# Block-diagonal copies of x0: eight small DMAs a group in place of a masked product on GpSimd

## The chip, the cores and the metric

One core of one Trainium2 chip runs the whole kernel. The metric is the device time of one execution in microseconds (us), as the median over the runs. TensorE is called PE, its weight loads PEld, VectorE DVE, ScalarE ACT, GpSimd POOL, and SyncE, which here only issues DMAs, SP.

## The reference

A batch of 512 samples goes through 39 embedding tables (rows of 16 numbers), a compressed interaction network of three layers, and a small network with two hidden layers. Cut to what matters:

```
e  = stack([tbl_f[ids[:, f]] for f in range(39)])          # x0: 512 x 39 x 16
xk = e
for W in (f0, f1, f2):                                     # three layers of 128 maps
    z   = einsum('bfd,bgd->bfgd', e, xk)                   # all products of fields
    cur = einsum('bpd,pm->bmd', z, W);  outs.append(cur);  xk = cur
z = sum(concatenate(outs, axis=1), axis=-1)                # summed over d
h = relu(concatenate([z, dense_ctx]) @ W_top1 + b_top1)
y = relu(h @ W_top2 + b_top2) @ W_top3
```

Layer 3 is needed only as a sum over d. So the kernel first forms, for each sample, the products of x0 and x2 summed over d (the "gram"), and multiplies these by `f2` afterwards.

## The kernel before

**Tiles.** The batch is cut into 4 chunks of 128 samples, a chunk into 4 groups of 32 samples, a group into 4 tiles of 8 samples by 16 d, which is 128 positions. There are 16 groups and 64 tiles. The groups are numbered 0 to 15 over the whole run here, and tile i of a group is i = 0 to 3.

**Layer 2, the bulk of the work.** For each tile PE forms 39 fields times 128 maps in 10 bank groups of four fields, by three matmuls each (L415, L416, L417), into a ring of five PSUM banks. Each bank has to be multiplied by x0 of that position and summed over fields. ACT does this for six banks (`prod`, L570). DVE does it for four (`scaled`, L705) and adds up the products of ACT (`added`, L711). PE refills a bank when its reader is done. After the last addition POOL folds the two sums of a tile in three instructions (L305, L307, L312) into `x2`.

**The gram.** PE multiplies `x2` of a tile by `x0diag` of that tile (L395). `x0diag` holds x0 eight times, one copy for each sample of the tile, and in copy r only the 16 partitions of sample r are not zero. In this way one matmul sums over d for each sample apart. ACT copies the result out (L557).

**Slots.** PE does the smaller work once a tile, after bank group 8. In tile i = 1 this is the transposition of x0 of the next group (L370), the first six matmuls of layer 1 of the next group (L382, x6), and the gram of the tile before. In i = 2 it is the other eight matmuls of layer 1, in i = 0 and i = 3 the gram alone. Layer 3 of the chunk before (L447) is in tile i = 1 of groups 4, 8 and 12, with the hidden layers in the tiles after it.

**Layer 1.** SP spreads x0 of a group for layer 1: one DMA to memory (L211), four back (L215), three copies (L221), three for `factor` (L224), six for `pairs` (L228). After tile i = 0 DVE multiplies three of the seven `pairs` of the next group (L668) and POOL multiplies the other four (L284). SP spreads group g + 2 during group g.

**POOL's order.** After the fold of i = 0 come the four products L284. After the fold of i = 1 there are six gathers of table rows (L273), of i = 2 four instructions for `x0diag` (L294) and one gather, of i = 3 three gathers. The waits around `x0diag` are: POOL waits until ACT has copied x0 of that group to `x0pos` and until the gram products of the group two before are done, and PE waits on `diag_ready` before the first gram product of a group.

Of the kernel before, what the change touches and what calls it, by code (L numbers as in the profile page):

```python
# [5 lines left out]
B, F0, D, M = 512, 39, 16, 128  # L6
FP = F0 + 1
# [8 lines left out]
NG = CH // GB  # L16
TB = 128 // D
GT = GB // TB
TPC = NG * GT
# [31 lines left out]
L1_IN = {1: range(0, VPAIRS), 2: range(VPAIRS, NK)}  # L51
X0P_IN = 1
L1_OUT = 2
VPAIRS_IN, PPAIRS_IN, DIAG_IN = 0, 0, 2
GATHERS_IN = {1: range(0, 6), 2: range(6, 7), 3: range(7, FPL)}

L3_IN, MLP1_IN, MLP2_IN, MLP3_IN = 1, 2, 3, 4
# [3 lines left out]
def zero(c):  # L61
    return isinstance(c, int) and c == 0
# [13 lines left out]
def x0_use(c, g):  # L76
    if zero(c):
        return g
    return c * 8 + (-4, -3, 2, 3)[g]
# [18 lines left out]
def build(nc, t):  # L98
    fp32, fp32r, i32, u32 = mybir.dt.float32, mybir.dt.float32r, mybir.dt.int32, mybir.dt.uint32
    ALU, ACT, AX = mybir.AluOpType, mybir.ActivationFunctionType, mybir.AxisListType  # L100
    ctx = ExitStack()
    with ctx:
        def sb(name, shape, dt=fp32):
            return ctx.enter_context(nc.sbuf_tensor(name, shape, dt))

        def sem(name):
            return ctx.enter_context(nc.semaphore(name))
# [8 lines left out]
        x0pos = sb("x0pos", [128, 2, GT, FP])  # L116
        x0diag = sb("x0diag", [128, 2, GT, TB, FP])
# [25 lines left out]
        h2 = sb("h2", [128, 2, CH])  # L143
        y = sb("y", [1, B])
        ident = sb("ident", [128, 128])
        rowmask = sb("rowmask", [128, TB])

        ybank = [ctx.enter_context(nc.psum_tensor(f"ybank{i}", [128, 512], fp32)) for i in range(RING)]
        l1bank = ctx.enter_context(nc.psum_tensor("l1bank", [128, 512], fp32))
# [11 lines left out]
        const_step, pad_ready = sem("const_step"), sem("pad_ready")  # L161
        w1_step = sem("w1_step")
        vpairs_ready, ppairs_ready = sem("vpairs_ready"), sem("ppairs_ready")
        diag_ready = sem("diag_ready")
        w2h_ready, w2l_ready = sem("w2h_ready"), sem("w2l_ready")
        l1_full, l1_drained = sem("l1_full"), sem("l1_drained")
        x1h_ready, x1_ready = sem("x1h_ready"), sem("x1_ready")
# [5 lines left out]
        gram_ready, gram_drained = sem("gram_ready"), sem("gram_drained")  # L173
        aux_full, aux_drained = sem("aux_full"), sem("aux_drained")
        mlp1_full, mlp1_drained = sem("mlp1_full"), sem("mlp1_drained")
        out_done = sem("out_done")
        CONSTS = 6

        block = ctx.enter_context(nc.Block())

        def by_parity(c, g, each):

            return c * (NG // 2 * each) + (g // 2 + 1) * each
# [10 lines left out]
        def _(sp):  # L194
# [6 lines left out]
            def spread(c, g):  # L201
# [25 lines left out]
                for k in range(1, NK):  # L227
                    sp.dma_start(pairs[0:PAIR_ROWS[k], p, k, :],  # L228
                                 x0per[k:k + PAIR_ROWS[k], p, :, :].rearrange("p b d -> p (b d)")
                                 ).then_inc(shifted_in[p][k], 16)  # L230

            spread(0, 0)
            spread(0, 1)
            sp.dma_start(w3[:], t["f2"].rearrange("(f g) m -> g f m", g=M)).then_inc(w3_in, 16)
            sp.dma_start(wt1[:], t["wt1"][0:384, :].rearrange("(k p) n -> p k n", p=128)).then_inc(top_in, 16)
# [7 lines left out]
            def chunk(c, last):  # L243
                for g in range(NG):
                    if not (last and g + 2 >= NG):
                        spread(c, g + 2)

            for c in range(NCH):
                chunk(c, c == NCH - 1)
# [5 lines left out]
        def _(pool):  # L255
# [28 lines left out]
                    nc.gpsimd.tensor_tensor(pairs[0:n, p, k, :], pairs[0:n, p, k, :], factor[0:n, p, :],  # L284
                                            ALU.mult).then_inc(ppairs_ready, 1)

            def spread_x0(c, g):
                p = g % 2
                if not (zero(c) and g < 2):

                    pool.wait_ge(gram_ready, c * TPC + (g - 1) * GT)
                pool.wait_ge(aux_drained, (x0_use(c, g) if g < NG else x0_use(c + 1, g - NG)) + 1)
                for i in range(GT):
                    last = nc.gpsimd.tensor_tensor(  # L294
                        x0diag[:, p, i, :, :], x0pos[:, p, i, :].unsqueeze(1).broadcast_to([128, TB, FP]),
                        rowmask[:].unsqueeze(2).broadcast_to([128, TB, FP]), ALU.mult)
                last.then_inc(diag_ready, 1)

            def fold(c, tt):
                slot = tt % 2  # L300
                done = c * TPC + tt
# [7 lines left out]
                if not (zero(c) and tt < GT):  # L309
# [4 lines left out]

            pool.sem_inc(joined, 2)
            nc.gpsimd.memset(ident[:], 0.0).then_inc(const_step, 1)
            nc.gpsimd.memset(rowmask[:], 1.0).then_inc(const_step, 1)
            nc.gpsimd.memset(x0pos[:, :, :, F0:FP], 1.0).then_inc(const_step, 1)
            pool.wait_ge(const_step, 3)

            nc.gpsimd.affine_select(out=ident[:], in_=ident[:], compare_op=ALU.not_equal, fill=1.0, base=0,
                                    pattern=[[-1, 128]], channel_multiplier=1).then_inc(const_step, 1)

            nc.gpsimd.affine_select(out=rowmask[:], in_=rowmask[:], compare_op=ALU.is_ge, fill=0.0, base=0,
                                    pattern=[[-D, TB]], channel_multiplier=1).then_inc(const_step, 1)
            pool.wait_ge(const_step, 5)
            nc.gpsimd.affine_select(out=rowmask[:], in_=rowmask[:], compare_op=ALU.is_ge, fill=0.0, base=D - 1,
                                    pattern=[[D, TB]], channel_multiplier=-1).then_inc(const_step, 1)
            pool.wait_ge(ids_in, 32)
            number_rows(0, 0)  # L330
            number_rows(0, 1)
# [1 line left out]
            gather(0, 1, range(FPL))  # L333
            number_rows(0, 2)
            pool.wait_ge(const_step, CONSTS)
            spread_x0(0, 0)
            gather(0, 2, range(FPL))

            def chunk(c, last):
                for tt in range(TPC - 1 if last else TPC):  # L340
                    g, i = tt // GT, tt % GT
                    more = not (last and g + 1 >= NG)
                    ahead = not (last and g + 3 >= NG)
                    fold(c, tt)
                    if i == PPAIRS_IN and more:
                        multiply_pairs(c, g + 1)
                    if i == DIAG_IN and more:
                        spread_x0(c, g + 1)
                    if i in GATHERS_IN and ahead:
                        if 0 in GATHERS_IN[i]:  # L350
                            number_rows(c, g + 3)
                        gather(c, g + 3, GATHERS_IN[i])
# [5 lines left out]
        def _(pe):  # L358
# [28 lines left out]
            def gram_product(c, g, i):  # L387

                tt = g * GT + i
                if i == 0:  # L390
                    pe.wait_ge(diag_ready, c * NG + (g + 1))
                pe.wait_ge(x2_ready, c * TPC + (tt + 1))
                if not (zero(c) and tt == 0):
                    pe.wait_ge(gram_drained, c * TPC + tt)
                nc.tensor.matmul(gbank[:, 0:TB * FP], x2[:, i, :],  # L395
                                 x0diag[:, g % 2, i, :, :].rearrange("p r f -> p (r f)"),
                                 start=True, stop=True).then_inc(gram_ready, 1)
# [128 lines left out]
        def _(act):  # L526
# [10 lines left out]
            def x0_positions(c, g):  # L537
                p = g % 2
                use = x0_use(c, g) if g < NG else x0_use(c + 1, g - NG)
                if not (zero(c) and g < 2):  # L540

                    act.wait_ge(acc_step, c * (TPC * NSTEPS) + ((g - 1) * GT + 1) * NSTEPS)
                    act.wait_ge(diag_ready, c * NG + (g - 1))
                act.wait_ge(aux_full, use + 1)
                nc.scalar.copy(x0pos[:, p, :, 0:F0],
                               aux[:, 0:GT * FP].rearrange("p (t f) -> p t f", f=FP)[:, :, 0:F0]
                               ).then_inc(aux_drained, 1)
# [95 lines left out]
        def _(dve):  # L643
            dve.sem_inc(acc_step, NSTEPS)

            nc.vector.memset(rows[128 - GB:128, :, FPL - 1:FPL, :], 0.0).then_inc(pad_ready, 1)
            nc.vector.memset(w1t[0:F0, 0, :], 0.0).then_inc(w1_step, 1)
            dve.wait_ge(w1_step, 1)
            dve.wait_ge(w1_in, 16 * 3)
# [148 lines left out]
```

## Time and profile before

| | |
|---|---|
| median of 3 runs | 721.11 us (720.94 to 722.81) |
| the profiled execution | 723.65 us, of it span 721.8 us |
| PE busy | 655.2 us (91%) |
| DVE busy | 527.3 us (73%) |
| POOL busy | 512.7 us (71%) |
| ACT busy | 486.1 us (67%) |
| mean granted TensorE clock | 0.983 of full speed |

Busy PE includes matmuls that wait inside the array, so 91% says only that PE sets the pace most of the time. The time lies in the places where PE is idle or slow, and in what makes it so.

### The profile page before, as it was taken

The numbers are of one execution on the slowest core, as the hardware profiler recorded it, in microseconds if no ns is written. First come the engines' busy times: TensorE is split into PE (matmuls) and PEld (weight loads), VectorE is DVE, ScalarE is ACT, GpSimd is POOL, SyncE is SP. The second block draws the span as 40 slices with busy tenths as digits, with TensorE's granted clock in tenths as the row PEclk, the third lists the DMA queues.
The fourth block names the chain that finished last, engine by engine and source line by source line (L and its number), as shares of the span: only waits on it lengthen the run. The fifth ranks groups of instructions, "written<-read, shape, count | busy, mean of one in ns | idle before, by whom it ended". The sixth has DMA issues, their size and how long they took to land.

```text
span 721.8 us, 10763 instructions
## 1 busy us (share of the span) xinstructions
PE 655.2 (91%) x2866; PEld 491.7 (68%) x2866; DVE 527.3 (73%) x1309; ACT 486.1 (67%) x1672; POOL 512.7 (71%) x499
## 2 busy tenths in 40 slices
PE   0389999899989989999899998999899998999997
PEld 0146766576768776767677886766577876777877
DVE  1258887979793586979886388887969359797980
ACT  2127877678773676968685485877768367787971
POOL 5867898878892686888788476898868568365420
PEclk9989999999999999999999999999999999999999
DMA  7248422130303003031311303113130301200000
GB/s 195 48 107 255 102 63 92 22 93 11 103 11 99 4 12 101 3 79 35 81 32 21 93 2 84 29 21 92 22 92 7 104 4 22 89 1 0 2 1 1
DMA packets 52653, 40.28 MB, mean 56 GB/s; under 512 B 26808, under 2 KB 36870, under 8 KB 52593
## 3 DMA queue, kind: packets, MB, share of 16 engines
q1 hardware_dynamic: 42433, 35.76, 17.5%
q0 software_dynamic: 5120, 1.29, 1.6%
q10 hardware_dynamic: 5040, 2.56, 1.4%
q8 instruction: 23, 0.38, 0.2%
q14 instruction: 37, 0.30, 0.1%
HBM read 9.95 MB, written 1.31 MB: 16 GB/s over the span
## 4 chain that ended last, share of the span: by engine, by line
PE 64%; POOL 12%; DVE 12%; issue 5%; ACT 4%; DMA 2%; SPq 1%; DVEq 0%; POOLq 0%; ACTq 0%
PE ybank L415 13%; PE ybank L417 13%; PE ybank L416 13%; PE l1bank L382 12%; DVE scaled L705 6%; POOL rows L273 5%; PE aux L447 5%; PE gbank L395 4%; DVE pairs L668 4%; ACT prod L570 3%; POOL both L305 2%; DVE added L711 2%; POOL x0diag L294 2%; POOL both L307 2%; POOL x L312 1%
## 5 line engine op out<-in xcount | busy, mean ns | idle before, releaser
L570 ACT ACTIVATE prod<-ybank,x0pos 128x128 f32<-128x128 f32 x1536 | 419.9, 386 | 76.6 <-PE ybank L417 36.1
L705 DVE SCALAR_TENSOR_TENSOR scaled<-ybank,x0pos,scaled 128x128 f32<-128x128 f32 x704 | 198.7, 341 | 122.7 <-PE ybank L417 121.2
L415 PE MATMUL ybank<-w2h,x1h 128*128 128x512 f32 (+1 forms) x640 | 263.5, 412 | 24.6 <-DVE scaled L705 23.0
L417 PE MATMUL ybank<-w2h,x1l 128*128 128x512 f32 (+1 forms) x640 | 250.0, 391 | 0.0
L416 PE MATMUL ybank<-w2l,x1h 128*128 128x512 f32 (+1 forms) x640 | 249.4, 390 | 0.0
L273 POOL DMA_INDIRECT rows<-in_table,row_ids x160 | 182.2, 1139 | 44.1 <-issue 37.5
L305 POOL TENSOR_TENSOR both<-scaled,added 128x512 f32<-128x512 f32 x63 | 86.0, 1365 | 124.5 <-DVE added L711 124.2
L711 DVE TENSOR_TENSOR added<-prod,added 128x512 f32<-128x512 f32 x192 | 160.4, 836 | 6.9 <-ACT prod L570 4.5
L415 PEld LDWEIGHTS ybank<-w2h,x1h 128*128 128x128 f32 x640 | 121.4, 190 | 59.5 <-DVE scaled L705 31.7
L416 PEld LDWEIGHTS ybank<-w2l,x1h 128*128 128x128 f32 x640 | 121.4, 190 | 24.4
L417 PEld LDWEIGHTS ybank<-w2h,x1l 128*128 128x128 f32 x640 | 121.7, 190 | 24.0
L382 PE MATMUL l1bank<-pairs,w 117*128 117x512 f32 (+1 forms) x224 | 107.0, 618 | 2.3 <-DVE pairs L668 2.3
L284 POOL TENSOR_TENSOR pairs<-pairs,factor 117x512 f32<-117x512 f32 (+1 forms) x60 | 86.3, 1468 | 0.0
L705 DVE SCALAR_TENSOR_TENSOR scaled<-ybank,x0pos,prod 128x128 f32<-128x128 f32 x256 | 71.5, 339 | 10.3 <-PE ybank L417 5.5
L382 PEld LDWEIGHTS l1bank<-pairs,w 117*128 117x128 f32 (+1 forms) x224 | 42.6, 197 | 46.7 <-issue 39.0
L557 ACT COPY gram<-gbank 128x320 f32<-128x320 f32 x64 | 48.5, 758 | 29.3 <-PE gbank L395 28.2
L294 POOL TENSOR_TENSOR x0diag<-x0pos,rowmask 128x320 f32<-128x320 f32 x64 | 58.8, 948 | 0.0
L307 POOL TENSOR_TENSOR both<-both 128x256 f32<-128x256 f32 x63 | 54.4, 864 | 4.9
L395 PE MATMUL gbank<-x0diag,x 128*128 128x320 f32 x128 | 45.8, 439 | 6.9 <-POOL x L312 6.4
L711 DVE TENSOR_TENSOR added<-prod 128x512 f32<-128x512 f32 x64 | 48.9, 764 | 0.1
L312 POOL TENSOR_TENSOR x<-both 128x128 f32<-128x128 f32 x63 | 40.5, 643 | 4.9
L551 ACT CAST x1h<-l1bank 128x512 fp32r<-128x512 f32 x16 | 9.4, 587 | 49.8 <-PE l1bank L382 49.8
(58 smaller groups left out, 282.6 us busy)
## 6 DMA issues: line engine op xcount, KB each, us to landing
pairs<-x0per SPq DMA_DIRECT2D x80, 234.0 KB
factor<-x0per SPq DMA_DIRECT2D x48, 78.0 KB
rows<-in_table,row_ids POOLq DMA_INDIRECT x160
gram<-in_f ACTq DMA_DIRECT2D x3, 832.0 KB, 11.2
x0per<-x0per SPq DMA_DIRECT2D x32, 78.0 KB
pairs<-x0per SPq DMA_DIRECT2D x16, 156.0 KB
bounce<-rows SPq DMA_DIRECT2D x16, 80.0 KB, 1.6
x0per<-bounce SPq DMA_DIRECT2D x48, 20.0 KB
```

What stands on the lines that cost most here:

```text
L273: nc.gpsimd.indirect_dma_start(rows[0:n, p, k, :], None, t["table"], bass.IndirectOffsetOnAxis(ap=row_ids[0:n, p, k:k + 1].bitcast(u32), a ...
L284: nc.gpsimd.tensor_tensor(pairs[0:n, p, k, :], pairs[0:n, p, k, :], factor[0:n, p, :], ALU.mult).then_inc(ppairs_ready, 1)
L294: last = nc.gpsimd.tensor_tensor(x0diag[:, p, i, :, :], x0pos[:, p, i, :].unsqueeze(1).broadcast_to([128, TB, FP]), rowmask[:].unsqueeze(2 ...
L305: nc.gpsimd.tensor_tensor(both[:], scaled[:, slot, :], added[:, slot, :], ALU.add).then_inc(joined, 1)
L382: last = nc.tensor.matmul(l1bank[:], w1[0:n, k, :], pairs[0:n, p, k, :], start=(k == 0), stop=(k == NK - 1))
L395: nc.tensor.matmul(gbank[:, 0:TB * FP], x2[:, i, :], x0diag[:, g % 2, i, :, :].rearrange("p r f -> p (r f)"), start=True, stop=True).then_ ...
L415: nc.tensor.matmul(out, x1h[:, p, pos], high, start=True, stop=False)
L416: nc.tensor.matmul(out, x1h[:, p, pos], low, start=False, stop=False)
L417: nc.tensor.matmul(out, x1l[:, p, pos], high, start=False, stop=True).then_inc(y_ready, 1)
L570: done = nc.scalar.activation(prod[:, n % PRODS, j * M:(j + 1) * M], ybank[q % RING][:, j * M:(j + 1) * M], ACT.Copy, scale=x0pos[:, p, i, ...
L705: last = nc.vector.scalar_tensor_tensor(out=scaled[:, slot, cols], in0=ybank[q % RING][:, cols], scalar=x0pos[:, p, i, f:f + 1], in1=start ...
L711: last = nc.vector.tensor_tensor(added[:, slot, :], terms[0], terms[1] if len(terms) > 1 else added[:, slot, :], ALU.add)
```

## The change

`x0diag` is set to zero once, by DVE at the start. For each group SP then issues eight DMAs, one for each sample r of a tile: each moves the 16 partitions of that sample from `x0pos` into copy r of `x0diag` (640 bytes a partition, in four runs of 160). They come behind the spread of a later group in SP's order. POOL's four instructions a group go, with the mask `rowmask` and what made it. PE, and ACT before it overwrites `x0pos`, wait on the DMAs' semaphores instead of `diag_ready`.

```diff
+            def diagonal(c, g):
+
+                p = g % 2
+                use = x0_use(c, g) if g < NG else x0_use(c + 1, g - NG)
+                sp.wait_ge(aux_drained, use + 1)
+                if zero(c) and g < 2:
+                    sp.wait_ge(diag_zero, 1)
+                    sp.wait_ge(const_step, CONSTS)
+                else:
+
+                    sp.wait_ge(gram_ready, c * TPC + (g - 1) * GT)
+                for r in range(TB):
+                    sp.dma_start(x0diag[r * D:(r + 1) * D, p, :, r, :], x0pos[r * D:(r + 1) * D, p, :, :]
+                                 ).then_inc(diag_in[p], 16)
+
             spread(0, 0)
+            diagonal(0, 0)
             spread(0, 1)
...
                 for g in range(NG):
                     if not (last and g + 2 >= NG):
                         spread(c, g + 2)
+                    if not (last and g + 1 >= NG):
+                        diagonal(c, g + 1)
...
-            def spread_x0(c, g):
-                p = g % 2
-                if not (zero(c) and g < 2):
-
-                    pool.wait_ge(gram_ready, c * TPC + (g - 1) * GT)
-                pool.wait_ge(aux_drained, (x0_use(c, g) if g < NG else x0_use(c + 1, g - NG)) + 1)
-                for i in range(GT):
-                    last = nc.gpsimd.tensor_tensor(
-                        x0diag[:, p, i, :, :], x0pos[:, p, i, :].unsqueeze(1).broadcast_to([128, TB, FP]),
-                        rowmask[:].unsqueeze(2).broadcast_to([128, TB, FP]), ALU.mult)
-                last.then_inc(diag_ready, 1)
...
-                    if i == DIAG_IN and more:
-                        spread_x0(c, g + 1)
...
                 if i == 0:
-                    pe.wait_ge(diag_ready, c * NG + (g + 1))
+                    pe.wait_ge(diag_in[g % 2], by_parity(c, g, 16 * TB))
...
-                    act.wait_ge(diag_ready, c * NG + (g - 1))
+                    act.wait_ge(diag_in[p], by_parity(c, g - 2, 16 * TB))
...
+            nc.vector.memset(x0diag[:], 0.0).then_inc(diag_zero, 1)
```

## Rows read from the trace of the kernel before

**Rows 1.** The page, groups: busy us, mean ns of one | idle before.
```profile
L294 POOL TENSOR_TENSOR x0diag<-x0pos,rowmask 128x320 f32<-128x320 f32 x64 | 58.8, 948 | 0.0
```

**Rows 2.** Waits over the whole span: us in total, times, longest.
```profile
PE gbank L395 <- POOL x L312: 6.4, 8, 0.9
```

**Rows 3.** The chain that ended last: start, us; layer 1's first block, once a group.
```profile
100.26 2.77 PE l1bank L382 x6
...
140.50 2.77 PE l1bank L382 x6
...
177.21 2.77 PE l1bank L382 x6
...
219.04 2.77 PE l1bank L382 x6
...
273.58 2.77 PE l1bank L382 x6
...
558.60 2.77 PE l1bank L382 x6
...
611.57 2.77 PE l1bank L382 x6
...
648.20 2.77 PE l1bank L382 x6
```

**Rows 4.** Timeline of PE: start, us, line, and in brackets the idle time before.
```profile
174.51 0.50 PE L415 MATMUL ybank<-w2h,x1h 128*128 128x512 f32 x1 [0.89 <-DVE scaled L705]
...
198.76 0.81 PE L395 MATMUL gbank<-x0diag,x 128*128 128x320 f32 x2 [0.88 <-POOL x L312]
...
206.95 0.81 PE L395 MATMUL gbank<-x0diag,x 128*128 128x320 f32 x2 [0.73 <-POOL x L312]
...
214.76 0.58 PE L415 MATMUL ybank<-w2h,x1h 128*128 128x512 f32 x1 [2.35 <-DVE scaled L705]
...
269.30 0.51 PE L415 MATMUL ybank<-w2h,x1h 128*128 128x512 f32 x1 [1.98 <-DVE scaled L705]
```

**Rows 5.** Stretches after two idle times of PE: the number after POOL is PEclk.
```profile
214.70:218.70 4.00, 3.94 (x11) 2.74 (x11) 3.93 (x8) 2.29 (x8) 4.00 (x4) 0.57 0.25 36
...
608.80:612.30 3.50, 3.43 (x15) 2.42 (x16) 3.43 (x7) 2.29 (x9) 3.50 (x4) 1.00 0.19 47
```

**Rows 6.** Timeline of POOL, groups 2 to 14.
```profile
165.02 1.29 POOL L305 TENSOR_TENSOR both<-scaled,added 128x512 f32<-128x512 f32 x1 [0.60 <-DVE added L711]
...
171.36 2.86 POOL L273 DMA_INDIRECT rows<-in_table,row_ids  x1 [0.30 <-issue]
...
203.57 1.31 POOL L305 TENSOR_TENSOR both<-scaled,added 128x512 f32<-128x512 f32 x1
...
262.57 1.31 POOL L273 DMA_INDIRECT rows<-in_table,row_ids  x1 [0.30 <-issue]
...
264.86 1.67 POOL L305 TENSOR_TENSOR both<-scaled,added 128x512 f32<-128x512 f32 x1 [0.98 <-DVE added L711]
...
642.67 2.86 POOL L305 TENSOR_TENSOR both<-scaled,added 128x512 f32<-128x512 f32 x1 [3.64 <-DVE added L711]
```

**Rows 7.** Timeline of DVE, groups 0 to 5.
```profile
57.78 0.68 DVE L668 TENSOR_TENSOR pairs<-x0per,factor 117x512 f32<-117x512 f32 x1
...
160.65 1.10 DVE L711 TENSOR_TENSOR added<-prod,added 128x512 f32<-128x512 f32 x1
...
170.94 0.67 DVE L711 TENSOR_TENSOR added<-prod,added 128x512 f32<-128x512 f32 x1
...
265.30 1.78 DVE L668 TENSOR_TENSOR pairs<-pairs,factor 117x512 f32<-117x512 f32 x1
```

**Rows 8.** Timeline of SP: start, us for all the issues of a row.
```profile
42.78 1.59 SPq L215 DMA_DIRECT2D x0per<-bounce  x4
...
52.25 4.91 SPq L228 DMA_DIRECT2D pairs<-x0per  x6
...
146.02 4.79 SPq L228 DMA_DIRECT2D pairs<-x0per  x6
```

More of the change, by code:

```diff
@@ L53 @@
 L1_OUT = 2
-VPAIRS_IN, PPAIRS_IN, DIAG_IN = 0, 0, 2
+VPAIRS_IN, PPAIRS_IN = 0, 0
 GATHERS_IN = {1: range(0, 6), 2: range(6, 7), 3: range(7, FPL)}
@@ L145, in build @@
         ident = sb("ident", [128, 128])
-        rowmask = sb("rowmask", [128, TB])
         ybank = [ctx.enter_context(nc.psum_tensor(f"ybank{i}", [128, 512], fp32)) for i in range(RING)]
@@ L163, in build @@
         vpairs_ready, ppairs_ready = sem("vpairs_ready"), sem("ppairs_ready")
-        diag_ready = sem("diag_ready")
+        diag_in, diag_zero = [sem("diag_in0"), sem("diag_in1")], sem("diag_zero")
         w2h_ready, w2l_ready = sem("w2h_ready"), sem("w2l_ready")
@@ L176, in build @@
         out_done = sem("out_done")
-        CONSTS = 6
+        CONSTS = 3
         block = ctx.enter_context(nc.Block())
@@ L316, in _ @@
             nc.gpsimd.memset(ident[:], 0.0).then_inc(const_step, 1)
-            nc.gpsimd.memset(rowmask[:], 1.0).then_inc(const_step, 1)
             nc.gpsimd.memset(x0pos[:, :, :, F0:FP], 1.0).then_inc(const_step, 1)
-            pool.wait_ge(const_step, 3)
+            pool.wait_ge(const_step, 2)
             nc.gpsimd.affine_select(out=ident[:], in_=ident[:], compare_op=ALU.not_equal, fill=1.0, base=0,
                                     pattern=[[-1, 128]], channel_multiplier=1).then_inc(const_step, 1)
[L324 to L328, printed above, removed]
             pool.wait_ge(ids_in, 32)
@@ L335, in _ @@
             pool.wait_ge(const_step, CONSTS)
-            spread_x0(0, 0)
             gather(0, 2, range(FPL))
```

## The prediction

> **What bounds the kernel now.** I read the chain that ended last, the waits, and then the timelines of PE, POOL and DVE in one pair of neighbouring groups. PE sets the pace, and what matters is which of its idle times the change moves. POOL's x0diag work is 58.8 us [rows 1], but PE waited for POOL only 6.4 us in all [rows 2]. The rest of POOL's influence goes through DVE.
>
> Layer 1's first block comes once a group, so the distances in [rows 3] are the lengths of groups: 40.24 us (group 1 to 2), 36.71 (2 to 3), 41.83 (3 to 4), 54.54 (4 to 5, with layer 3), 52.97 (12 to 13, with layer 3), 36.63 (13 to 14). Long and short groups alternate. Four things make the difference, and all lie near the place where DVE multiplies `pairs` after tile 0.
>
> - The short groups have one idle time there, 0.89 us at 174.51 [rows 4]: DVE's three multiplies hold up the next bank.
> - In the long ones the same place costs 2.35 us, at 214.76 [rows 4]. DVE and POOL stretched each other there. Groups 5, 9 and 13 show 1.98 us, as at 269.30 [rows 4], when one multiply took 1.78 us instead of 0.68 [rows 7].
> - After the idle time the granted clock was 0.57 in 214.7 to 218.7, which is a stay at the lower level of 1.2 GHz. After the one in group 13 it stayed at 1.00, the 2.4 GHz level [rows 5]. Five of the seven such idle times were followed by a low stretch, two of the three of 1.98 us. Its price is 54.54 - 52.97 = 1.57 us [rows 3], as group 5 had one and group 13 none.
> - In a long pair PE also waits 0.88 us in tile 3 and 0.73 in the next tile 0 for POOL's `x2` [rows 4].
>
> What chooses between short and long is POOL's third gather after the fold of tile 3. In the short group it starts at 171.36, 0.42 us after the start of DVE's last addition (170.94), is shut out through all three multiplies and takes 2.86 us [rows 6, 7]. DVE runs free, and the fold comes late, which costs PE nothing. In group 5 it starts at 262.57, is done at 263.88, and the fold (264.86) is on time: it falls into DVE's first multiply, gets in before the second, and PE idles 1.98 us [rows 6, 7].
>
> **The change part by part.**
>
> (a) POOL loses four instructions a group, 58.8 / 16 = 3.7 us, between the fold of tile 2 and a gather. In groups 1, 3, 6 and 10 this made the fold of tile 3 late, e.g. at 203.57 [rows 6], and so the 0.73 us wait in the next tile 0. That wait goes. The 0.88 us wait before it comes from six gathers in tile 1 and doesn't depend on x0diag.
>
> (b) In the other groups the fold of tile 3 was on time (165.02) [rows 6]. But x0diag ran against DVE's additions: the one at 160.65 took 1.10 us instead of 0.67 [rows 7], and two neighbours lost some more, together about 0.6 us. Without this DVE ends tile 3 about 0.5 us sooner, while the end of tile 0 is set by PE and stays. So POOL's fold and its three gathers start about 0.5 us earlier against DVE's multiplies. The third gather would then start before the last addition instead of 0.42 us into it, slip through as in group 5, and leave the fold on time. The short pattern would become the 1.98 us pattern. In the former long groups, with (a), the fold of tile 3 leads by about 6.5 to 6.9 us, between the two known cases (171.36 - 165.02 = 6.3 us to the third gather in the short one), so I expect the 1.98 us pattern there too.
>
> The Trainium skill (SBUF — State Buffer, "Who interferes with whom") says that a DVE instruction with two SBUF inputs contends with a GpSimd instruction that reads SBUF, and that the one that issues second blocks until the first is finished. The stretched pairs agree (1.67 and 1.78 us [rows 6, 7]). The fold at 642.67 doesn't: it was asked for during the first multiply and was shut out through the second and third too, 2.86 us [rows 6].
>
> (c) The sum for "1.98 us everywhere". A short group of 36.71 us becomes 36.71 - 0.89 + 1.98 = 37.8 without a low clock. Between 100.26 and 648.20 lie 547.94 us [rows 3]. There are nine plain groups of this kind (340.2), three with layer 3 at 52.97 (158.9), and the last at 36.63, as POOL has no more gathers before group 14. Together 535.7: 12.2 less. Group 1's own place gives back 1.1: 11.1 less. To this come the low stretches. Thirteen places at 2 in 3 are 8.7, times 1.57 is 13.6 us more. The result is +2.5 us.
>
> (d) SP gets 8 issues a group, 128 in all. The trace has 0.4 us an issue for four small DMAs (1.59 / 4) and 0.8 for those of 117 partitions (4.79 / 6) [rows 8]. Mine have 16 partitions, nearer to the small ones: 3.2 us, at most 6.4. In the steady state they start when the issues of `pairs` end (150.8) and are landed well before 165, while PE needs them in the slot of tile 1 after 177.21 [rows 3, 8]. SP next waited for gathers until 175, so nothing behind them is late. I cost it at nothing. Were the cover gone, it would be 3 to 8 us a group.
>
> The Trainium skill (DMA: Bandwidth & Descriptors, "Rules for kernel authors" and "Anatomy of one DMA") speaks against small transfers: a fixed cost of about 2 us each, so coalesce. By an estimate from that page eight in series would take 16 us; they would still land before they are needed.
>
> (e) At the start `diagonal(0, 0)` stands in front of `spread(0, 1)`. The bounce of group 1 was held up by earlier traffic until 42.78, so of 3.2 us some 1.3 remain. DVE needs the first `pairs` at 57.78 and the moved ones from 58.4 on, while the issues began at 52.25 [rows 7, 8]; I judge 2 to 3 us of slack, from landings of about 3 us. Cost 0, at most 2 us and one low stretch, 3.5.
>
> (f) The memset of DVE at the start is not in the trace; DVE idles there until its weights are in. ACT's new wait is for DMAs landed a group earlier. Both nothing. Nothing else is queued behind them. Packets of the new DMAs meet the gathers' own, which have most of a group of slack.
>
> The profiled execution took 723.65 us, of it 721.8 span. The differences above are taken in it and carried to the median of 721.11, 2.5 below. Forecast: 721.1 + 2.5 = **723.6 us**. With 5 low stretches it is 717.8, with all 13 it is 730.4, so its own range is 718 to 731.
>
> **The rivals.**
>
> - **The short pattern stays short** because DVE's end in tile 3 hardly moves. Then only the four long groups change: -0.73 - 0.37 each and half a low stretch less, together -4.9, at most -9.1. Time 716 (712 to 717). For it: the additions' stretch may pass to the gather that now stands there. Against: three additions were stretched, and PE alone would allow DVE an earlier end.
> - **DVE keeps the port** whenever the fold meets the first multiply, as at 642.67. Every plain group is then 36.7 us, the places with 1.98 us lose 1.1 us, and the low stretches go: ten at 36.7 and three at 51.9 make 523, -25; with 0.88 us for `x2` kept in nine of them -17. Time 696 to 704, I take 701. Against: where gathers had just been running, three folds of three got in. The two that did not came after 3.6 us and more of idleness of POOL.
> - **Slower: the 2.35 us pattern everywhere.** This is so if the third gather starts between 0 and 0.4 us after the start of the last addition: late enough to delay the fold and early enough not to be shut out. That adds 0.37 us in 13 places to the forecast and low stretches at 3 in 4: +4.8 + 1.7. Time 730. It takes a shift of under 0.4 us, while I expect more.
> - **Little of the above**: the patterns mix, or the start costs its bound. 715 to 727.
>
> **How the numbers follow.** The forecast case has 0.43. It is spread about +2.5 by the number of low stretches: 0.04 faster, 0.16 same, 0.23 slower. The short pattern stays: 0.20, all but 0.01 faster. DVE keeps the port: 0.15, faster. The 2.35 us pattern: 0.10, slower. Mixed: 0.12, as 0.05, 0.03 and 0.04. Bound for a difference that a measurement can tell: 0.3%, 2.2 us. Together faster 0.43, same 0.20, slower 0.37. The range 702 to 730 takes in the upper part of the fast rival and leaves out somewhat under 2 in 10. The forecast case's own range stands above, as cases of both signs hold most of the chance.
>
> **What the profile would show.** No L294 on POOL, eight issues a group on SP of about 0.4 us. No PE wait of 0.73 for `x2` in tile 0. The fold after tile 0 within 0.1 us of the last addition's end in all groups, DVE's second multiply at 1.7 to 1.8 us, PE idle 1.98 us before L415, and some nine low stretches of the clock. The forecast is wrong if the third gather still takes 2.86 us, or if the folds at this place take 2.86 us with multiplies of 0.68. It is wrong in its cover if PE waits for a DMA at L395.

## The result, and the profile after

After: 705.53 us median (703.74 to 705.83, 4 runs); before, on the same chip, 721.49 us. The ratio is 0.9771, 95% interval 0.9749 to 0.9793: the change made the kernel 2.3% faster. I had forecast 723.6 us, slightly slower; the 0.43 that I gave to "faster" came almost wholly from the rivals. The profiled execution took 705.4 us, of it 703.6 span, 18.2 less than before. The medians differ by 16.0, as the profiled execution before lay 2.2 above its median.

From the page after, the groups (busy us, mean ns of one | idle before) and the DMA issues:

```profile
L410 PE MATMUL ybank<-w2h,x1h 128*128 128x512 f32 (+1 forms) x640 | 263.2, 411 | 18.6 <-DVE scaled L701 17.0
L310 POOL TENSOR_TENSOR both<-scaled,added 128x512 f32<-128x512 f32 x63 | 100.2, 1591 | 175.3 <-DVE added L707 175.1
L290 POOL DMA_INDIRECT rows<-in_table,row_ids x160 | 166.6, 1041 | 46.6 <-issue 39.2
L390 PE MATMUL gbank<-x0diag,x 128*128 128x320 f32 x128 | 45.0, 432 | 0.5 <-DVE x L733 0.5
...
x0diag<-x0pos SPq DMA_DIRECT2D x128, 10.0 KB
```

The products of [rows 1] are gone. PE no longer waits for POOL before the gram products: the 6.4 us of [rows 2] are 0, and L390 waits 0.5 us for DVE alone. Where the time went is in the distances of layer 1's first block, from the chain that ended last (it answers to [rows 3]):

```profile
64.67 2.77 PE l1bank L377 x6
...
101.20 2.77 PE l1bank L377 x6
...
137.72 2.77 PE l1bank L377 x6
...
174.24 2.77 PE l1bank L377 x6
...
210.76 2.77 PE l1bank L377 x6
...
264.86 3.14 PE l1bank L377 x6
...
629.96 2.77 PE l1bank L377 x6
```

Every plain group now takes 36.5 to 36.6 us, but for 36.9 behind group 5. The four long ones (40.24 us from 100.26 in [rows 3], 41.83 from 177.21, and two more of 41.87 and 41.36) took 165.3 together and take 146.1: -19.2 us. All the others together changed by -0.3, the time ahead of the first distance by +1.2 (63.49 to 64.67). That is -18.3, the 18.2 of the span but for rounding.

In a long group four things went, the idle times of [rows 4] among them: 0.88 and 0.73 us before L395; 2.35 became 0.74; and in three of the four the stay at 1.2 GHz behind it, 1.57 us. The first two cost more than their own length: with them a tile 3 took 8.40 us instead of 7.26 and the tile 0 behind it 8.21 instead of 7.23, together 2.1 us. One plain place after, all engines' timeline in the words of [rows 4, 6, 7]:

```profile
167.18 0.86 DVE L701 SCALAR_TENSOR_TENSOR scaled<-ybank,x0pos,scaled 128x128 f32<-128x128 f32 x3
167.22 0.92 POOL L290 DMA_INDIRECT rows<-in_table,row_ids  x1 [0.31 <-issue]
167.96 0.68 DVE L707 TENSOR_TENSOR added<-prod,added 128x512 f32<-128x512 f32 x1
168.56 0.69 DVE L664 TENSOR_TENSOR pairs<-x0per,factor 117x512 f32<-117x512 f32 x1
168.72 2.86 POOL L310 TENSOR_TENSOR both<-scaled,added 128x512 f32<-128x512 f32 x1 [0.58 <-DVE added L707]
169.16 1.29 DVE L664 TENSOR_TENSOR pairs<-pairs,factor 117x512 f32<-117x512 f32 x2
...
171.54 0.50 PE L410 MATMUL ybank<-w2h,x1h 128*128 128x512 f32 x1 [0.74 <-DVE scaled L701]
```

The third gather starts 0.74 us before the last addition and is short (0.92, not 2.86), and the fold is on time, 0.16 us into the first multiply: all of that I had forecast. But then the fold is shut out through all three multiplies, as at 642.67 in [rows 6], DVE runs free, and PE idles 0.74 us, not 1.98. Only groups 5, 9 and 13 kept the pattern that I had expected everywhere:

```profile
254.10 0.68 DVE L707 TENSOR_TENSOR added<-prod,added 128x512 f32<-128x512 f32 x1
254.27 1.31 POOL L290 DMA_INDIRECT rows<-in_table,row_ids  x1 [0.30 <-issue]
255.02 0.87 DVE L701 SCALAR_TENSOR_TENSOR scaled<-ybank,x0pos,scaled 128x128 f32<-128x128 f32 x3 [0.24 <-PE ybank L412]
255.81 0.69 DVE L707 TENSOR_TENSOR added<-prod,added 128x512 f32<-128x512 f32 x1
256.40 0.69 DVE L664 TENSOR_TENSOR pairs<-x0per,factor 117x512 f32<-117x512 f32 x1
256.57 1.67 POOL L310 TENSOR_TENSOR both<-scaled,added 128x512 f32<-128x512 f32 x1 [0.99 <-DVE added L707]
257.00 2.92 DVE L664 TENSOR_TENSOR pairs<-pairs,factor 117x512 f32<-117x512 f32 x2
...
261.01 0.50 PE L410 MATMUL ybank<-w2h,x1h 128*128 128x512 f32 x1 [1.98 <-DVE scaled L701]
```

The clock behind the two places, by stretches as in [rows 5]: 0.58 behind the idle time of 1.98 us, 1.00 around that of 0.74 us.

```profile
262.20:266.20 4.00, 4.00 (x13) 2.34 (x12) 3.97 (x7) 2.40 (x9) 3.88 (x3) 0.58 0.18 47
170.00:174.00 4.00, 3.26 (x16) 2.15 (x15) 3.93 (x11) 2.65 (x11) 3.84 (x4) 1.00 0.29 43
```

The start cost more than I had said (nothing). The timeline after:

```profile
38.84 5.24 SPq L243 DMA_DIRECT2D x0diag<-x0pos  x8
...
44.12 0.59 SPq L210 DMA_DIRECT2D bounce<-rows  x1
...
58.69 2.17 DVE L664 TENSOR_TENSOR pairs<-pairs,factor 117x512 f32<-117x512 f32 x2 [0.66 <-DMA pairs<-x0per]
...
61.95 0.50 PE L410 MATMUL ybank<-w2h,x1h 128*128 128x512 f32 x1 [2.88 <-DVE scaled L701]
```

Eight issues take 5.24 us of SP, 0.65 each. They stand in front of group 1's chain of transfers, DVE waits 0.66 us for one of these, and PE idles 2.88 us. On the other side PE began tile 0 at 46.4 instead of 48.4. Of that 0.5 us is POOL's doing: DVE's first multiply, at 35.49 in both traces, took 0.69 us instead of 1.16 without `x0diag` beside it. The rest is the clock in layer 1's first block: before, the granted clock was 0.50 from 40 to 44 us, with matmuls of 1.06 us; after it was 1.00 there, with 0.59. The change need not be the cause, as e3, e8 and e10 have a low stretch there again. But tile 0 took 8.40 us instead of 6.76, at a granted clock of 0.64 from 46 to 50 us, where before had 1.00. Sooner by 2.0, later by 1.6 in tile 0 and 1.6 in tile 1: these are the 1.2 us. They are the difference of two executions, and the start varies: in the traces of e7 and e9, which leave it as it is here, tile 0 took 6.73 and 6.75 us, but PE then idled 3.93 and 4.03 us.

Two questions were left: is it the work taken from POOL, or the transfers, that brought the time; and what decides whether the fold gets in.

### The profile page after: what moved, and what is told of

Same layout as the page of the kernel before. It is cut to its first block, busy times and chain, and to the rows that moved or that the text cites. A ratio compares the mean times of both kernels' runs of the same rounds, so it can differ in the third digit from the quotient of the medians.

```text
span 703.6 us, 10825 instructions
## 1 busy us (share of the span) xinstructions
PE 648.9 (92%) x2866; PEld 490.3 (70%) x2866; DVE 509.5 (72%) x1310; ACT 482.6 (69%) x1672; POOL 440.9 (63%) x432
## 3 DMA queue, kind: packets, MB, share of 16 engines
q1 hardware_dynamic: 52673, 37.08, 19.2%
q0 software_dynamic: 5120, 1.29, 1.7%
HBM read 9.95 MB, written 1.31 MB: 16 GB/s over the span
## 4 chain that ended last, share of the span: by engine, by line
PE 70%; ACT 9%; DVE 9%; DMA 3%; SPq 3%; issue 3%; POOL 2%; DVEq 0%; ACTq 0%
PE ybank L410 15%; PE ybank L412 14%; PE ybank L411 14%; PE l1bank L377 13%; ACT prod L565 9%; PE aux L442 5%; DVE scaled L701 4%; PE gbank L390 4%; DVE pairs L664 4%; POOL rows L290 1%; DVE added L707 1%; PE aux L472 1%; PE aux L365 1%; SPq L243 1%; DMA bases<-in_bases 1%
## 5 line engine op out<-in xcount | busy, mean ns | idle before, releaser
L310 POOL TENSOR_TENSOR both<-scaled,added 128x512 f32<-128x512 f32 x63 | 100.2, 1591 | 175.3 <-DVE added L707 175.1
L290 POOL DMA_INDIRECT rows<-in_table,row_ids x160 | 166.6, 1041 | 46.6 <-issue 39.2
L707 DVE TENSOR_TENSOR added<-prod,added 128x512 f32<-128x512 f32 x192 | 147.7, 769 | 7.7 <-ACT prod L565 6.4
L377 PE MATMUL l1bank<-pairs,w 117*128 117x512 f32 (+1 forms) x224 | 104.4, 603 | 2.9 <-DVE pairs L664 2.7
L301 POOL TENSOR_TENSOR pairs<-pairs,factor 117x512 f32<-117x512 f32 (+1 forms) x60 | 93.2, 1580 | 0.0
L377 PEld LDWEIGHTS l1bank<-pairs,w 117*128 117x128 f32 (+1 forms) x224 | 41.1, 191 | 46.0 <-issue 36.6
L312 POOL TENSOR_TENSOR both<-both 128x256 f32<-128x256 f32 x63 | 47.7, 757 | 4.9
L390 PE MATMUL gbank<-x0diag,x 128*128 128x320 f32 x128 | 45.0, 432 | 0.5 <-DVE x L733 0.5
L390 PEld LDWEIGHTS gbank<-x0diag,x 128*128 128x128 f32 x128 | 24.1, 189 | 18.3 <-issue 14.4
L442 PEld LDWEIGHTS aux<-gram,w 128*128 128x128 f32 x312 | 35.4, 192 | 1.8 <-ACT gram L552 1.3
```

Of the source, the lines that this page charges most:

```text
L290: nc.gpsimd.indirect_dma_start(rows[0:n, p, k, :], None, t["table"], bass.IndirectOffsetOnAxis(ap=row_ids[0:n, p, k:k + 1].bitcast(u32), a ...
L310: nc.gpsimd.tensor_tensor(both[:], scaled[:, slot, :], added[:, slot, :], ALU.add).then_inc(joined, 1)
L377: last = nc.tensor.matmul(l1bank[:], w1[0:n, k, :], pairs[0:n, p, k, :], start=(k == 0), stop=(k == NK - 1))
L390: nc.tensor.matmul(gbank[:, 0:TB * FP], x2[:, i, :], x0diag[:, g % 2, i, :, :].rearrange("p r f -> p (r f)"), start=True, stop=True).then_ ...
L442: last = nc.tensor.matmul(aux[:, 0:CH], w3[:, f, :], gram[:, f, :], start=(f == 0), stop=(f == F0 - 1))
L707: last = nc.vector.tensor_tensor(added[:, slot, :], terms[0], terms[1] if len(terms) > 1 else added[:, slot, :], ALU.add)
```

## The experiments

The ratios are to the kernel before on the same chip, with 95% intervals. Unless the text says otherwise an edit is made to the changed kernel. All additions write scratch tiles that nobody reads; the outputs are computed in full in every kernel.

### e1: POOL gets as much work back

The four products a group, and the four at the start, are computed from constants.

```diff
+            def scrap_products():
+                for i in range(GT):
+                    nc.gpsimd.tensor_tensor(
+                        scrap[:, i, :, :], xs[:].unsqueeze(1).broadcast_to([128, TB, FP]),
+                        mask[:].unsqueeze(2).broadcast_to([128, TB, FP]), ALU.mult)
...
+                    if i == 2 and more:
+                        scrap_products()
```

> The changed kernel, and POOL still does the four masked products a group at the old place, from a constant into a buffer that nobody reads. Theory P (the gain came from POOL's timing alone: where its gathers and folds fall against DVE's multiplies): the long and short groups come back, four PE waits of 0.9 and four of 0.7 us for x2, gaps of 2.35 us, 719 to 725 us. Rival Q (it came from the path of x0diag itself, which PE now gets from a DMA long before it needs it): stays at 704 to 707 us.

Measured: 725.41 us, ratio 1.0044 (1.0016 to 1.0073). The old patterns are back: idle times of 2.35 us in four groups, waits of 0.79 to 0.88 and of 0.70 to 0.73 for `x2`, and the third gather shut out again in the others:

```profile
214.64 2.86 POOL L293 DMA_INDIRECT rows<-in_table,row_ids  x1 [0.31 <-issue]
217.51 1.30 POOL L319 TENSOR_TENSOR both<-scaled,added 128x512 f32<-128x512 f32 x1
```

So the whole gain comes from taking the four instructions off POOL. The transfers bring nothing and may cost a little at the start, where PE here idled 4.39 us (4.03 in e9, without these products).

### e2: the first copies behind group 1's spread

```diff
-            diagonal(0, 0)
             spread(0, 1)
+            diagonal(0, 0)
```

> The changed kernel with the first eight DMAs issued behind the spread of group 1 instead of in front of it. In the changed kernel DVE's second multiply of group 0 waited for a DMA, PE idled 2.88 us at 59 us against 0.74 in later groups. Theory: the eight issues of 5.2 us in front cost this, so PE's idle time there goes to 0.7 to 1.3 us, and the run to 702.5 to 704 us. Rival: group 0's multiplies meet POOL's fold anyway (1.98 us pattern), 705.

Measured: 703.53 us, 0.9717 (0.9668 to 0.9765). The first idle time is 1.29 us again, but the delay has moved on: in group 1 DVE waits for the `pairs` of group 2.

```profile
94.29 1.41 DVE L664 TENSOR_TENSOR pairs<-pairs,factor 117x512 f32<-117x512 f32 x2 [2.22 <-DMA pairs<-x0per]
96.79 0.80 PE L410 MATMUL ybank<-w2h,x1h 128*128 128x512 f32 x1 [3.19 <-DVE scaled L701]
```

The interval overlaps that of the change (0.9749 to 0.9793), so its 2 us are not told from nothing. (The trace is that of the longest of its five executions, 706.92 us, with 10.2 us at the lower clock behind this place.) The order alone does not remove the cost, since SP is behind in the first two groups.

### e3: the fold waits for DVE's three multiplies

```diff
-            def fold(c, tt):
+            def fold(c, tt, last):
...
+                if tt % GT == 0 and not (last and tt // GT + 1 >= NG):
+                    pool.wait_ge(*multiplied(c, tt // GT + 1, VPAIRS - 1))
```

> The changed kernel, with POOL's fold of tile 0 waiting until DVE has done its three multiplies. Theory P: groups 5, 9 and 13 lose the idle time of 1.98 us and the low clock stretch behind it (14.1 us for tile 1 becomes 11.4), and group 0 some of its 2.9; the others are unchanged, as POOL was shut out there anyway: 696 to 698.5 us. Rival (the idle time in those three comes from the hidden layer's matmuls in PE's slot, not from the port): 705, or slower if the wait makes POOL late.

Measured: 698.08 us, 0.9655 (0.9604 to 0.9707), span of the profiled execution 693.4. The place in group 5:

```profile
257.32 1.28 POOL L312 TENSOR_TENSOR both<-scaled,added 128x512 f32<-128x512 f32 x1 [2.80 <-DVE pairs L666]
...
258.33 0.50 PE L412 MATMUL ybank<-w2h,x1h 128*128 128x512 f32 x1 [0.35 <-DVE scaled L703]
```

From the last addition's start to the next bank's first matmul it is now 3.58 us (254.75 to 258.33), against 5.20 (255.81 to 261.01). The low clock stretches behind groups 5, 9 and 13 are gone. The fold is 1.89 us late, which costs nothing (in tile 2 of group 3, for one, PE keeps its 10.64 us). The contention is what PE waited for, and it can be ordered away.

### e4: the same wait in the kernel before

The edit of e3 in the kernel before, `x0diag` still on POOL.

> The kernel before with that same wait, x0diag still computed on POOL. Theory P: DVE's multiplies are never cut into, so the seven idle times of 2 us and over and their five low clock stretches go (about 1.5 us each, 1.57 each), 700 to 708 us, though the products for x0diag remain. Rival (what counts is POOL's load, which is untouched): POOL gets later still, PE waits more for x2, 719 to 728.

Measured: 700.94 us, 0.9682 (0.9633 to 0.9732). No idle time above 1.3 us is left from tile 0 on; the waits for `x2` of 0.70 to 0.89 us are. More than the change's gain (0.9771, 0.9749 to 0.9793) is to be had without the change, by one wait. With that wait, the transfers are worth 2.9 us (to 698.08), which the intervals don't separate.

### e5: e2 and e3 together

> The changed kernel with the fold of tile 0 waiting for DVE's multiplies and the first eight DMAs behind the spread of group 1. If the two places are separate, the gains add: 695 to 697 us. If the wait already hides what the start cost, it equals the version with the wait alone, 698.

Measured: 695.57 us, 0.9630 (0.9608 to 0.9653). Group 1 still idles 2.71 us.

### e6 and e7: is it backlog, idleness of POOL, or the last gather?

e6 gives PE one more filler block in the slot ahead of each tile 0, as a late layer's work does in groups 5, 9 and 13; e7 gives POOL a memset of 64 columns behind its gathers.

```diff
+                if i == GT - 1 and not (g == 0 and not zero(c)) and not (c == NCH - 1 and g == NG - 1):
+                    keep_busy(1)
```

```diff
+                        if i == 3:
+                            nc.gpsimd.memset(xs[:], 0.0)
```

> The changed kernel with one more pair of matmuls (0.86 us, result unused) in PE's slot of tile 0 in the groups that have no hidden layer there. In both traces the fold gets the port between DVE's first and second multiply where DVE runs 1.7 us behind PE's tile and is shut out where it runs 2.1 us or more behind. Theory L (DVE's backlog decides): PE later by 0.8 brings DVE to 1.7 us behind, so these groups take the 1.98 us pattern: 0.86 + 1.24 and mostly 1.57 more in each of ten groups, 730 to 745 us. Rival I (what decides is how long POOL had been idle, or whether its last gather had been held up): only the 0.86 us in each, 714 to 717.

> The changed kernel with a memset of 64 columns on POOL behind the three gathers of tile 3, so that POOL's last instruction before the fold is short, unhindered and later. Theory L: nothing changes, groups 5, 9 and 13 keep 1.98 us and the others about 0.74, 704 to 707. Rival I: groups 5, 9 and 13 lose the 1.98 us pattern (697 to 700), or the others take it (over 715).

Measured, one execution each: e6 742.62 us, and all groups 1 to 14 took the 1.98 us pattern (fold 1.67, second multiply 1.78), in group 14 too, where POOL had been idle for 5.0 us. Group 3:

```profile
177.15 0.87 DVE L703 SCALAR_TENSOR_TENSOR scaled<-ybank,x0pos,scaled 128x128 f32<-128x128 f32 x3 [0.38 <-PE ybank L414]
...
178.70 1.67 POOL L310 TENSOR_TENSOR both<-scaled,added 128x512 f32<-128x512 f32 x1 [1.07 <-DVE added L709]
179.14 2.91 DVE L666 TENSOR_TENSOR pairs<-pairs,factor 117x512 f32<-117x512 f32 x2
```

The later PE made DVE pause 0.38 us for the last bank, where in the changed kernel it does not pause. e7 took 705.66 us, and no pattern changed. POOL's idle time and its last instruction don't decide. The backlog theory L passed here; e8 puts it to the test.

### e8: DVE late on purpose

```diff
+                        if n == NSTEPS - 1 and not zero(c) and tt == GT:
+                            nc.vector.memset(xs[:], 0.0)
```

> The changed kernel with one more memset of 416 columns (about 0.4 us) on DVE before the last addition of tile 0 in groups 5, 9 and 13 alone. Theory L: DVE is then 2.1 us behind PE, keeps the port through its three multiplies, and the three places lose 1.98 - 0.9 us and the low clock stretch of 1.57 each: more work, and 697 to 700 us. Rival I or the hidden layer's matmuls themselves: 1.98 us becomes 2.4, 705.5 to 707.

Measured: 706.46 us, 0.9796 (0.9760 to 0.9832). DVE is 0.4 us further behind PE in groups 5, 9 and 13, and the fold still gets in; PE idles 2.36 us there. How far DVE lags at the multiplies doesn't decide, unless the memset itself lets the fold in (see e13).

### e9 and e10: a memset in DVE's pause

In groups 5, 9 and 13 DVE pauses 0.24 us for PE ahead of the last three products. A memset of 416 columns (e9), of 128 in e10, is put there.

```diff
+                        if q == 9 and not zero(c) and tt == GT:
+                            nc.vector.memset(xs[:], 0.0)
```

> The changed kernel with the memset of 416 columns (0.4 us) on DVE in groups 5, 9 and 13, now in front of the last three products with a bank instead of behind them. In the traces so far POOL's fold gets in between DVE's multiplies in every group where DVE had paused for PE's bank (0.2 to 0.4 us) just before these three, 1.4 to 1.8 us before the first multiply, and is shut out wherever DVE had run on for 3.6 us and more. Theory S (that pause decides): the memset covers it, DVE keeps the port, the three places fall from 1.98 us to under 1 and lose their low stretches, 696 to 700 us. Rival (something else of these groups, such as the hidden layer's work in PE's slot): 705.5 to 707 us.

> The same with 128 columns (0.17 us), less than the pause of 0.23 us, so that DVE still stops for the bank for some 0.1 us. Theory S, if any pause decides: as the changed kernel, 704 to 707 us. If the length of the pause decides: as the longer memset, 696 to 700.

Measured: e9 707.17 us, 0.9789 (0.9754 to 0.9825), e10 703.94 us in its one execution. The pattern stays, with idle times of 1.97 and 1.92 us. The timeline of e9 in group 5:

```profile
255.80 0.68 DVE L710 TENSOR_TENSOR added<-prod,added 128x512 f32<-128x512 f32 x1
256.52 0.41 DVE L699 MEMSET xs<- 128x416 f32 x1
```

The addition ends at 256.48 and the memset starts 37 ns later, while DVE's other instructions start some 80 ns before the one ahead of them ends (as at 255.80 and 0.68, 258.10 after 257.50 + 0.68 in the same timeline). So a break was still there, a very short one, though with a memset behind it. That led to theory C: the fold gets in only if the unbroken run of DVE's overlapping instructions began late, with the last three products.

### e11: the best order of the start

e5, and the loads of the late layers' and top weights moved behind group 2's spread and group 1's copies.

```diff
+                    if zero(c) and g == 0:
+                        late_weights()
```

> The version with the wait and the later first DMAs, and the loads of weights for the last layers (which nobody needs before 200 us) moved behind the spread of group 2 and its DMAs for x0diag. In that version DVE waited for the pairs of group 2 and PE idled 2.71 us in group 1. Theory: SP and the queue were taken by these loads, the idle time goes to 0.8 and a low clock stretch with it: 691.5 to 694 us. Rival: the place is bound by the table gathers and nothing changes, 695.6.

Measured: 694.42 us, 0.9614 (0.9582 to 0.9646). Group 1's idle time is 0.75 us instead of 2.71. But PE began tile 0 at 46.66 instead of 44.84, and it took 8.38 us instead of 6.76 (clock 0.70 from 46 to 50 us), so little is left. It is the fastest version of all, 1.6% below the changed kernel; over e5 the gain of 1.2 us is within the intervals.

### e12: the pause filled with instructions that overlap

```diff
+                        if q == 7 and not zero(c) and tt == GT:
+                            for n, f in enumerate(GROUPS[q][:2]):
+                                nc.vector.scalar_tensor_tensor(
+                                    out=xs[:, n * 128:n * 128 + 128], in0=ybank[q % RING][:, 0:M], scalar=x0pos[:, p, i, f:f + 1],
+                                    in1=start[:, 0:M], op0=ALU.mult, op1=ALU.add)
```

> The changed kernel, with two more multiply-adds on VectorE (128 x 128, into a scratch tile, read by nobody) in groups 5, 9 and 13 alone, in the step of two thirds of the way through the scaled stacks, so that VectorE no longer pauses ahead of the last three products and the stream of its instructions that overlap is not broken there. Theory C (the fold gets in between the first and the second multiply only if VectorE's stream had a break, however short, at the last three products): groups 5, 9 and 13 then show the short pattern, the fold shut out through three multiplies, gap 0.74 instead of 1.98, and the low clock stretch behind each goes (about 1.6 each): 697 to 700 us. Theory R (something else marks these groups, such as their late layer's work): the pattern stays, 705.5 to 707 us.

Measured: 695.94 us, 0.9653 (0.9609 to 0.9696). Group 5:

```profile
253.26 0.68 DVE L713 TENSOR_TENSOR added<-prod,added 128x512 f32<-128x512 f32 x1
253.86 0.86 DVE L707 SCALAR_TENSOR_TENSOR scaled<-ybank,x0pos,scaled 128x128 f32<-128x128 f32 x3
...
255.40 2.87 POOL L311 TENSOR_TENSOR both<-scaled,added 128x512 f32<-128x512 f32 x1 [1.56 <-DVE added L713]
255.84 1.28 DVE L665 TENSOR_TENSOR pairs<-pairs,factor 117x512 f32<-117x512 f32 x2
...
258.21 0.50 PE L411 MATMUL ybank<-w2h,x1h 128*128 128x512 f32 x1 [0.55 <-DVE scaled L707]
```

More work for DVE made the kernel faster. The addition ends at 253.26 + 0.68 = 253.94, after the next product began at 253.86, so the run is unbroken; the fold is shut out (2.87), and the multiplies take 0.68. It was so in all three groups, without any wait for the fold.

### e13: a memset where there was no break

```diff
+                        if q == 9 and i == 0 and (zero(c) or tt != GT):
+                            nc.vector.memset(xs[:, 0:16], 0.0)
```

> The changed kernel, with a memset of 16 columns on VectorE ahead of the last three products before tile 0 of every group except 5, 9 and 13: a break in the stream of overlapped instructions where there was none, of some 0.1 us. Theory C: these groups now take the pattern of groups 5, 9 and 13 (the fold gets in behind the first multiply, which costs 1.24 us each, and mostly 1.57 more through a low clock stretch behind it), ten to twelve of them: 720 to 735 us, or more than my forecast's mechanism gave. Theory R: 705 to 707 us, gaps of 0.74 to 0.9 as before.

Measured: 732.6 us, 1.0149 (1.0102 to 1.0195). Group 3:

```profile
175.89 0.33 DVE L704 SCALAR_TENSOR_TENSOR scaled<-ybank,x0pos,scaled 128x128 f32<-128x128 f32 x1
175.90 0.07 DVE L699 MEMSET xs<- 128x16 f32 x1
...
176.13 0.60 DVE L704 SCALAR_TENSOR_TENSOR scaled<-ybank,x0pos,scaled 128x128 f32<-128x128 f32 x2
...
177.41 1.68 POOL L311 TENSOR_TENSOR both<-scaled,added 128x512 f32<-128x512 f32 x1 [0.59 <-DVE added L710]
177.85 2.91 DVE L665 TENSOR_TENSOR pairs<-pairs,factor 117x512 f32<-117x512 f32 x2
...
181.86 0.50 PE L411 MATMUL ybank<-w2h,x1h 128*128 128x512 f32 x1 [2.39 <-DVE scaled L704]
```

A memset of 0.07 us, once in each of these groups, costs 27 us. DVE was never idle for it: the product beside it runs from 175.89 to 176.22, and the next one begins at 176.13. The break lies only between the memset's end at 175.97 and that next start. All fourteen groups 1 to 14 let the fold in. In the eleven plain places the idle time went from 0.74 to 2.38 us (11 x 1.64 = 18.0); four of them got a low clock stretch (together 7.7 by the lengths of their tile 1); 1.8 more stand in group 0. That is 27.5 of the 27.9 us between the profiled spans (731.5 - 703.6).

## Why the prediction was wrong

**(a)** holds for the 0.73 us wait. It fails for the 0.88 us wait, of which I said that it "doesn't depend on x0diag". It stood in tile 3 of the same groups and went with the rest. In group 3, counted from layer 1's first block, the fold ahead of the six gathers starts at 5.6 us instead of 6.5, and the fold behind them at 16.2 instead of 18.1. e1, which puts the work back on POOL, has this wait again. By which steps it hangs on `x0diag` was not taken apart.

**(b)**, that DVE ends tile 3 earlier and the third gather slips ahead of the last addition, is right: the gather is 0.92 us long (1.31 in groups 5, 9 and 13) and the fold on time (within 0.1 us) in all groups. The shift was larger than my 0.5 us. In group 3 the third gather went from 0.42 us behind the last addition's start to 0.74 ahead of it: 0.4 us by the earlier fold and 0.75 because the fold's last part and the second gather were shorter (0.46 and 0.95 us instead of 0.84 and 1.32).

**The failed step** is the one from there to **(c)**: that a fold which is on time "gets in before the second" multiply. I took it from [rows 6, 7] in group 5 and from three cases of three, and set the fold at 642.67, which was on time and shut out, aside as a matter of POOL's idleness. That reason is refuted by e6 (5.0 us of idleness, and the fold got in) and by the changed kernel itself, where POOL idled 0.58 us before the fold of 168.72 and was shut out. The rival "DVE keeps the port", to which I gave 0.15, is what happened in all plain groups. Its 701 us was too low, as groups 5, 9 and 13 kept 1.98 us and their low clock stretches (e3 shows that without these it is 698), and the start cost 1.2 us.

**What the runs showed in its place.** In eleven traces the fold doesn't wait for the multiplies (before, after, e1, e2, e6 to e10, e12, e13), and groups 1 to 14 give 154 places. Call it a break when over 25 ns lie between the end of one of DVE's instructions and the start of the next. In every place where POOL was shut out, the last break lay 3.6 us or more before the first multiply. In every place but one where it was not, there was a break within the last 1.6 us. The one is group 1 of e2, where DVE paused 2.22 us for a DMA between its first and second multiply, and the fold was done in that pause.

Two edits turned the pattern with ordinary instructions, in all the groups in which they acted. e12 filled DVE's pause, and the fold was shut out. e6 made DVE pause in eleven groups where it had not, and the fold got in. e13 let the fold in in the same eleven groups, by a memset.

One rival is told apart from this by e13 alone. Where DVE pauses for PE's last bank it also follows PE more closely. With a pause, its last three products begin 0.38 to 0.45 us after PE's last matmul of that bank begins (0.56 in e9); it is 0.64 us in e12, and 0.83 or more wherever else POOL was shut out. Only in e13 was it 0.87 and the fold got in. So either the break decides, or that distance does and a memset lets POOL in by itself. The break explains all the runs with one cause; that the memset has no effect of its own is not shown. How long an unbroken run has to be, between 1.6 and 3.6 us, and by what means DVE keeps POOL out, stay open too.

This also tells why the gain was so large. In the long groups of before the break was made by PE's wait for `x2`. DVE, one step on in the timeline of before:

```profile
208.39 0.87 DVE L705 SCALAR_TENSOR_TENSOR scaled<-ybank,x0pos,scaled 128x128 f32<-128x128 f32 x3 [0.18 <-PE ybank L417]
```

PE stands 0.73 us at 206.95 [rows 4], so DVE pauses 0.18 us at 208.39, so the fold gets in at 210.67, so DVE's multiplies are slow and PE idles 2.35 us, and then the clock falls. I had priced the small wait at itself, 0.73 us. It belonged to a chain of about 4.8 us by the idle times and the clock, 0.88 + 0.73 + 1.61 + 1.57, and of 5.3 by the length of the group (41.83 to 36.5). That this pause was the cause there is argued from the trace and from e6, which made such a pause and got the fold in; the wait for `x2` alone was not given back to the changed kernel.

The Trainium skill (SBUF — State Buffer, "Who interferes with whom") has the second engine block until the first one's instruction is finished. The pairs of 1.67 and 1.78 us fit that; the fold of 2.86 us, shut out through three of DVE's instructions, doesn't, and it is the common case here. I had noted the exception and let the rule stand in the sum.

**(d)** The issues took mostly 0.60 to 0.65 us each and 5.2 a group (5.05 to 6.17), inside my bounds of 3.2 and 6.4 but above the value that I took. In the steady state they are covered, as I said: SP is done with them at 154.0 in group 2, the last has landed at 155.2, and PE never waits for a DMA at L390. The eight were down 6.4 us after the first issue (148.8), so they did not go in series, as the estimate of 16 us has it. **(e)** I took 0 and had at most 3.5. Between the two traces the start lost 1.2 us, inside that bound: 1.6 us of later `pairs` and 1.6 of a low clock stretch, against 0.5 us that POOL's absence gave, which I hadn't counted, and 1.5 by a clock that was not low in layer 1's first block, which I can't put down to the change. **(f)** The memset took 2.19 us at 1.59 us, while DVE had nothing else to do; nothing waited for it. In the rival "the short pattern stays short" my terms, 4 x 1.10 and half a stretch of 1.57, make -5.2 and not -4.9; nothing hangs on it.

## What to carry to other kernels

A pattern seen in three cases of three is not understood until the case that breaks it is; here that case was in the trace. Where two engines shut each other out, ask which of them had run without a pause, and don't price an idle time at its length before asking what it does to the order behind it. An explicit wait that keeps the two apart cost nothing here, as the waiting engine had slack, and by itself was worth more than the whole change (3.2% in e4 against 2.3%).

## What the runs showed of the hardware

A POOL instruction that becomes ready during a DVE `tensor_tensor` can be shut out until three DVE instructions are done. It then took 2.86 us: a fold asked for in the first of three multiplies, or an indirect gather asked for in the addition ahead of them. It got in, at the price of 1.1 us for DVE's next multiply (1.5 in the long groups of before), where DVE had paused for PE shortly before, by 0.16 to 0.38 us in the traces of before, after and e6. A pause of 32 to 37 ns went with it too, but only beside a memset (e8, e9, e10). A memset on DVE starts otherwise than its other instructions: 37 ns after the end of the addition before it in e9, where other pairs overlapped by 80 ns. An issue of 16 partitions by SP took 0.60 to 0.65 us in most cases, more than one of 0.4 for the small transfers of [rows 8].
